# Scan stage: feed-forward work spread as one and a half halves per slot, down projection tile by tile, decays in two SBUF buffers

## The chip, the cores and the metric

The kernel runs on one core of a Trainium2 chip. The metric is the device time of one execution in microseconds (us). The unchanged kernel takes 1888.23 us, the median of three runs (1886.31 to 1891.99).

## The reference, cut to what matters

Four layers work on `x` of 4 x 512 x 512 (four sequences of 512 rows, width 512), all in fp32:

```
x = x + quantised_experts(layernorm(x), fw, ctx)          # front stage
x = x + ghost_ffn(layernorm(x))                           # scan stage, this change
x = x + selective_scan(ctx, z=layernorm(x))               # scan stage, this change
x = x + top8_of_32_experts(layernorm(x))                  # last stage

ghost_ffn(h):   g, u = h @ Wg.T, h @ Wu.T                 # 512 -> 1376, weights lut[idx]
                return (silu(g) * u) @ Wd.T               # 1376 -> 512
selective_scan: state = state * exp(dt * A) + (dt * u) * B   # along 512 steps, 16 states, 512 channels
                y = sum over states of state * C, + D * u
                return y * silu(z)
```

The scan itself reads only `ctx`; `z` is what joins it to the feed-forward.

## The kernel before, in words

The front stage forms the first layer, the weights `lut[idx]` and the scan's inputs (dt, du = dt * u, u, and the rows B and C) and stores them in DRAM. The last stage routes rows to experts. Between them lies the scan stage, in the function `mix_and_experts_block`, and the change is in it alone.

The scan stage has 64 slots (`g`): 4 sequences (`b`) of 16 slots (`l`), four slots for each of four groups of 128 channels (`k`), each slot with 4 of the 16 states. A slot does the following.

- POOL (`inputs_product`, L1438, issued one slot ahead): `st = B * du`, 128x2048. It waits until the products of the slot before the running one are done (`prod_ready`), that is, until the running slot has begun.
- ACT (`decay`, L1856): for each state `dA = exp(A * dt)`, 128x512. It writes one buffer, the PSUM bank `YY[:, 0, :]`, so that it waits for the scan before it (`scanned`).
- DVE (`scan`, L2150): `st = scan(dA, st)`, four times; (`products`, L2158): `st = st * C`, 128x1024, twice, after the third and the fourth scan.
- PE (`sum_states`, L1629): adds the states of a slot in PSUM by matmuls with the identity; the skip term `u * D` (ACT `skip_path`, L1872) joins at the end of a group, and ACT `copy_y` (L1880) takes the sum out.

Beside that runs the feed-forward of the same sequence in 22 halves (11 chunks of 128 hidden units by 2 halves of 256 rows). A half is: PE `up` (L1603, 2 x 12 matmuls in three fp32r parts, into `G`), ACT `tanh` (L1862), DVE `hidden` (L2132 and L2134, each with `G` in PSUM as one input), ACT `high_half` (L1868), DVE `low_half` (L2141), PE `down` (L1617, 6 matmuls of 512 columns, into `Dp`). `halves_of_slot` gives the first three slots of a sequence no half, slots 3, 4, 6 and 15 one, the others two; `down` comes two slots later, a whole half at a time, all of it held back around slot 6.

Around that lie, for each sequence: `moments(0)` and `aggregate` on DVE in slot 0, `scale_and_shift` on POOL (L1444 to L1447, four small operations) and `normalise` on ACT in slot 1, `rows_transposes` on PE and `rows_high` on ACT in slot 2, `rows_low` on DVE (L2171) in slot 3. The residual of the sequence before is added in slot 2 (L2165), its `z` is formed in slots 3 to 5 (`z_by_tanh` on POOL, L1452, 128x512, four times), `z_transposes` put it into `Dp` in slot 6, and `gated` (L2180) and `second_residual` (L2188) follow in slots 6 and 7.

Each engine runs its instructions in the order written in its loop over `g`. The SP queue holds all loads. `dt` and `du` have two buffers, `u` has two, the up weights two, the down weights three.

```
def scan(step):                       # DVE
    ...
    r = st[:, g % STBUF, n, :]
    nc.vector.tensor_tensor_scan(r, dA, r, 0.0, ALU.mult, ALU.add).then_inc(scanned, 1)
```

Of the kernel before, what the change touches and what calls it, by code (L numbers as in the profile page):

```python
# [6 lines left out]
P = 128  # L7
# [10 lines left out]
DC = D // P  # L18
# [861 lines left out]
NG = 4  # L880
# [5 lines left out]
FIRST_SLOT = 3  # L886
ONE_IN = (3, 4, 6, 15)
Z_SLOT = 6
UPW = 2 * D
# [53 lines left out]

def halves_of_slot(g):

    b, l = divmod(g, UNITS)
    if g < 0 or b >= NB or l < FIRST_SLOT:
        return []
    done = sum(1 if k in ONE_IN else 2 for k in range(FIRST_SLOT, l))
    return [HALVES * b + done + k for k in range(1 if l in ONE_IN else 2)]  # L950


def downs_of_slot(g):

    l = g % UNITS
    if l == Z_SLOT - 1:
        return []
    early = halves_of_slot(g - 3) if l == Z_SLOT else []
    return early + halves_of_slot(g - 2)


def mix_and_experts_block(nc, d, s, out, filled, w_out):
# [4 lines left out]
    with ExitStack() as ctx:  # L967
# [11 lines left out]
        state_at = ident_at + 2048  # L979
        weight_at = state_at + 94208  # L980
        half_at = weight_at + 45056
        row_at = half_at + 20480
# [12 lines left out]
        nmr = few("nmr", [P, 3, TT], F32)  # L995

# [28 lines left out]
        u = sb("u", [P, 2, S], F32)  # L1025
        sb = Place(nc, "moe_", half_at, row_at)
# [9 lines left out]
        sb = Place(nc, "moe_", row_at, small_at)  # L1036
# [32 lines left out]
        dA = YY[:, 0, :]  # L1069
        Y = YY[:, 1, :].rearrange("p (t n) -> p t n", t=TT)  # L1070
        T = G[:, :, :, :].rearrange("p q v n -> p q (v n)")

# [5 lines left out]
        u_in = [sem(f"u_in{i}") for i in range(2)]  # L1078
# [29 lines left out]
        yz_ready = sem("yz_ready")  # L1108
# [101 lines left out]
        def _(sp):  # L1210
# [10 lines left out]
            def load_u(b, c):  # L1221
                k = DC * b + c
                if k > 1:
                    sp.wait_ge(unit_done, GROUPS * (k - 1))
                sp.dma_start(u[:, k % 2, :], s["U"][b][:, c, :]).then_inc(u_in[k % 2], 16)
# [48 lines left out]
            load_b(0, 0)  # L1274
            load_c(0, 0)
            load_x(0)
# [11 lines left out]
            load_u(0, 1)  # L1288
            ups, downs = 2, 2
            for g in range(ALL):  # L1290
# [12 lines left out]
                if q == 1 and g > GROUPS and k + 1 < NB * DC:  # L1303
                    load_column((k + 1) // DC, (k + 1) % DC)
                    load_u((k + 1) // DC, (k + 1) % DC)
# [3 lines left out]
                while downs < NB * CH and downs < DNBUF or (  # L1309
                        downs < NB * CH and 2 * (downs - DNBUF) + 1 in downs_of_slot(g)):  # L1310
                    load_down(downs)
                    downs += 1
                if l == 10:
# [103 lines left out]
        def _(pool):  # L1417
# [80 lines left out]
            inputs_product(0)  # L1498
            for g in range(ALL):
                b, l = divmod(g, UNITS)  # L1500
                if l == 1:
                    scale_and_shift(0, b)
# [7 lines left out]
                if l == 9 and b > 0:  # L1510
# [54 lines left out]
        def _(pe):  # L1565
            pe.wait_ge(pool_made, 5)

            def rows_transposes(b):
                pe.wait_ge(norm_ready[0], TT * b + TT)
                if b > 0:  # L1570
                    pe.wait_ge(x2_ready, b)
                for c in range(DC):
                    for t in range(TT):
                        last = nc.tensor.transpose(Dp[:, c, t * P:(t + 1) * P], xn[:, t, c * P:(c + 1) * P], ident[:, :])
                    last.then_inc(xT_ready, 1)

            def z_transposes(b):
                pe.wait_ge(zz_ready, TT * b + TT)
                if b + 1 < NB:
                    pe.wait_ge(lo_ready, b + 2)  # L1580
                for t in range(TT):
                    for c in range(DC):
                        at = slice(t * P, (t + 1) * P)
                        nc.tensor.matmul(Dp[:, t, c * P:(c + 1) * P], xn[:, c, at], ident[:, :],
                                         is_transpose=True, start=(c == 0), stop=False)
                        last = nc.tensor.matmul(Dp[:, t, c * P:(c + 1) * P], xt[:, b % 2, c, at], ident[:, :],
                                                is_transpose=True, start=False, stop=(c == DC - 1))
                    last.then_inc(zT_ready, 1)

            def up(i):  # L1590
                b, h = divmod(i, HALVES)
                j, half = CH * b + h // 2, h % 2
                if h == 0:
                    pe.wait_ge(hi_ready, DC * b + DC)
                    pe.wait_ge(lo_ready, b + 1)
                pe.wait_ge(up_in[j % UPBUF], 16 * (j // UPBUF) + 16)
                if i > 1:
                    pe.wait_ge(h_ready, i - 1)
                cols = slice(half * HALF, (half + 1) * HALF)
                for v in range(2):  # L1600
# [4 lines left out]
                last.then_inc(gu_ready, 1)  # L1605

            def down(i):
# [3 lines left out]
                pe.wait_ge(dn_in[j % DNBUF], 16 * (j // DNBUF) + 16)  # L1611
                pe.wait_ge(hlo_ready, i + 1)
                if h == 0 and b > 0:
                    pe.wait_ge(yz_ready, b)
                for t in range(HT):
                    for n, (hid, part) in enumerate(((hhi, 0), (hhi, 1), (hlo, 0))):
                        last = nc.tensor.matmul(Dp[:, half * HT + t, :], hid[0:rows, i % HBUF, t * P:(t + 1) * P],  # L1617
                                                wdn[0:rows, j % DNBUF, part, :],
                                                start=(h // 2 == 0 and n == 0), stop=(h // 2 == CH - 1 and n == 2))
                last.then_inc(half_done, 1)  # L1620

            def sum_states(g, part):
# [10 lines left out]
                if q == GROUPS - 1:  # L1633
                    pe.wait_ge(ud_ready, k + 1)
                    for t in range(TT):
                        last = nc.tensor.matmul(Y[:, t, :], u[:, k % 2, t * P:(t + 1) * P], ident[:, :],
# [3 lines left out]
            for g in range(ALL + 2):  # L1640
                b, l = divmod(g, UNITS)
                ups, downs = halves_of_slot(g), downs_of_slot(g)
                if 0 < g <= ALL:
                    sum_states(g - 1, 1)
                if l == Z_SLOT and b > 0:
                    z_transposes(b - 1)
                if l != Z_SLOT:
                    for i in downs:
                        down(i)
                if l == 2:  # L1650
                    rows_transposes(b)
                for i in ups:
                    up(i)
                if g < ALL:
                    sum_states(g, 0)
                if l == Z_SLOT:
                    for i in downs:
                        down(i)
            def choice_transposes(b, t):
# [9 lines left out]
                else:  # L1669
                    pe.wait_ge(norm_ready[2], n + 1)  # L1670
                    if t == 0:
                        pe.wait_ge(yz_ready, NB)
# [43 lines left out]
            z_transposes(NB - 1)  # L1716
# [121 lines left out]
        def _(act):  # L1838
# [7 lines left out]
            def decay(step):  # L1846
# [23 lines left out]
            def skip_path(k):  # L1870
                act.wait_ge(u_in[k % 2], 16 * (k // 2) + 16)
                nc.scalar.activation(u[:, k % 2, :], u[:, k % 2, :], ACT.Copy,  # L1872
                                     scale=dskip[:, k % DC:k % DC + 1]).then_inc(ud_ready, 1)
# [17 lines left out]
            def rows_high(b, c):  # L1891
# [3 lines left out]
                nc.scalar.activation(xThi[:, c, :], Dp[:, c, :], ACT.Copy).then_inc(hi_ready, 1)  # L1895
# [96 lines left out]
            decay(0)  # L1992
            for g in range(ALL):
# [4 lines left out]
                def aside(t):  # L1998
                    if l == 1:
                        normalise(0, b, xt[:, b % 2, :, :], t)  # L2000
# [497 lines left out]
```

## Time and profile before

| | us |
|---|---|
| median of 3 runs | 1888.23 |
| the profiled execution, its own time | 1889.96 |
| its span, first to last instruction | 1888.2 |
| front stage, to the first scan | 532.7 |
| scan stage, first scan to the last product | 532.7 to 1178 |
| routing | 1178 to about 1250 |
| expert stage | about 1250 to 1888.2 |

An engine's busy time counts an instruction from its start to its end in the records, waiting inside the instruction included. "Idle before" is time in which an engine had no instruction running, and what ended it stands behind the arrow. The chain of waits in this profile reaches back over the last 20 us only and says nothing of the scan stage, so that the stage is read from the windows, the groups and the timeline.

### The profile page before, as it was taken

To read this page: it belongs to the slowest core of one execution; us is meant where nothing else is said; L and a number is where in the kernel's file an instruction comes from. 1 tells how busy PE (TensorE), PEld (TensorE's weight loads), DVE (VectorE), ACT (ScalarE), POOL (GpSimd) and SP (SyncE) were. 2 spreads that over 40 slices of the span, in tenths; PEclk is the share of its full clock that TensorE was granted. 3 is DMA by queue.
4 is the path that set the end of the run, shared out by engine and by line. 5 is a ranking of instruction groups with operands and counts; after the bars stand their busy time and mean duration, and the time that the engine had idled before them with its cause. 6 is when DMAs were issued, how large, how long until landed. Compare 5 with 4: busy or idle time off the path is not lost. (4 is left out here: it accounts for less than half of the span.)

```text
span 1888.2 us, 26253 instructions
## 1 busy us (share of the span) xinstructions
PE 1535.6 (81%) x9320; PEld 1311.2 (69%) x9328; DVE 1311.7 (69%) x1918; ACT 910.4 (48%) x1579; POOL 794.1 (42%) x477
## 2 busy tenths in 40 slices
PE   5858778676528987996898799647899999999895
PEld 3445355454428976895797699646789998989785
DVE  6677586786569999999999998624445555555452
ACT  3444546445234444345444444414556666666563
POOL 1010000010054456446555553367735766762555
PEclk9878788887759988997998899859999999999998
DMA  7988799985582591384369146359999999999875
GB/s 211 342 282 269 279 322 369 334 270 170 182 312 106 180 350 62 127 301 192 107 229 345 62 143 232 152 213 341 385 360 232 252 265 253 260 252 232 214 171 76
DMA packets 187941, 445.46 MB, mean 236 GB/s; under 512 B 41616, under 2 KB 43664, under 8 KB 177568
## 3 DMA queue, kind: packets, MB, share of 16 engines
q1 hardware_dynamic: 115040, 283.37, 44.3%
q0 software_dynamic: 31760, 74.48, 16.8%
q10 hardware_dynamic: 41008, 85.89, 12.6%
q8 instruction: 77, 1.26, 0.3%
q14 instruction: 56, 0.46, 0.1%
HBM read 246.77 MB, written 205.28 MB: 239 GB/s over the span
## 5 line engine op out<-in xcount | busy, mean ns | idle before, releaser
L1438 POOL TENSOR_TENSOR mix_st<-mix_Bb,mix_du 128x2048 f32<-128x2048 f32 x64 | 293.4, 4584 | 268.0 <-DVE mix_st L2158 255.5
L2150 DVE TENSOR_TENSOR_SCAN mix_st<-mix_YY,mix_st 128x512 f32<-128x512 f32 x256 | 311.7, 1218 | 46.6 <-POOL mix_st L1438 24.2
L1856 ACT ACTIVATE mix_YY<-mix_dt,mix_A 128x512 f32<-128x512 f32 x256 | 176.9, 691 | 275.0 <-DVE mix_st L2150 270.9
L1482 POOL DMA_INDIRECT out_x<-moe_ys,moe_meta x130 | 211.6, 1628 | 192.7 <-ACT moe_ys L1982 82.0
L1603 PE MATMUL mix_G<-mix_xThi,mix_wup 128*128 128x256 f32 x1408 | 271.4, 290 | 15.8 <-issue 14.9
L1603 PEld LDWEIGHTS mix_G<-mix_xThi,mix_wup 128*128 128x128 f32 x1408 | 230.3, 198 | 18.9 <-issue 17.5
L1764 PE MATMUL mix_Dp<-moe_xhi,moe_whi 128*128 128x288 f32 x768 | 233.4, 304 | 0.9 <-DVE moe_wlo L2254 0.8
L1764 PE MATMUL mix_Dp<-moe_xlo,moe_whi 128*128 128x288 f32 x768 | 227.5, 296 | 0.0
L1764 PE MATMUL mix_Dp<-moe_xhi,moe_wlo 128*128 128x288 f32 x768 | 227.5, 296 | 0.0
L1629 PE MATMUL mix_YY<-mix_ident,mix_st 128*128 128x128 f32 x1024 | 144.7, 296 | 89.7 <-DVE mix_st L2158 89.7
L2264 DVE TENSOR_TENSOR moe_xlo<-mix_G,moe_xhi 128x512 fp32r<-128x512 f32 (+1 forms) x160 | 102.0, 638 | 164.5 <-ACT moe_xhi L1945 161.4
L435 PE MATMUL front_L<-front_oh,front_pick 128*128 128x512 f32 x528 | 176.2, 471 | 43.7 <-ACT front_wst L582 27.0
L1603 PE MATMUL mix_G<-mix_xTlo,mix_wup 128*128 128x256 f32 x704 | 203.4, 289 | 0.0
L1629 PEld LDWEIGHTS mix_YY<-mix_ident,mix_st 128*128 128x128 f32 x1024 | 125.5, 152 | 103.6 <-DVE mix_st L2158 51.7
L742 DVE TENSOR_SCALAR front_oh<-front_idx,front_kcol 128x1536 fp32r<-128x1536 int32 x176 | 176.5, 1048 | 14.1 <-PE front_L L435 10.5
L435 PEld LDWEIGHTS front_L<-front_oh,front_pick 128*128 128x128 f32 x528 | 109.0, 219 | 92.6 <-DVE front_oh L742 41.2
L2158 DVE TENSOR_TENSOR mix_st<-mix_st,mix_Cb 128x1024 f32<-128x1024 f32 x128 | 160.2, 1251 | 1.1
L1464 POOL DMA_INDIRECT x_by_expert<-moe_XB,moe_where x128 | 130.7, 1021 | 63.6 <-issue 50.7
L1764 PEld LDWEIGHTS mix_Dp<-moe_xhi,moe_whi 128*128 128x128 f32 x768 | 145.6, 190 | 6.6 <-issue 2.5
L1764 PEld LDWEIGHTS mix_Dp<-moe_xlo,moe_whi 128*128 128x128 f32 x768 | 145.8, 190 | 2.3
L1764 PEld LDWEIGHTS mix_Dp<-moe_xhi,moe_wlo 128*128 128x128 f32 x768 | 145.3, 189 | 0.0
L2254 DVE TENSOR_TENSOR moe_wlo<-moe_raw,moe_whi 128x768 fp32r<-128x768 f32 (+1 forms) x96 | 100.2, 1045 | 63.6 <-ACT moe_whi L1934 63.6
(216 smaller groups left out, 3059.8 us busy)
## 6 DMA issues: line engine op xcount, KB each, us to landing
x_by_expert<-front_zeros ACTq DMA_DIRECT2D x16, 4480.0 KB, 23.4
mix_wup<-w_halves SPq DMA_DIRECT2D x44, 1024.0 KB, 5.6
moe_raw<-in_ew SPq DMA_DIRECT2D x32, 1280.0 KB, 8.3
moe_xt<-x_by_expert SPq DMA_DIRECT2D x128, 256.0 KB, 8.5
mix_wdn<-w_halves SPq DMA_DIRECT2D x44, 512.0 KB, 6.4
front_idx<-in_idx SPq DMA_DIRECT2D x44, 384.0 KB, 8.9
w_halves<-front_wst SPq DMA_DIRECT2D x44, 384.0 KB, 7.8
mix_Bb<-bc_rows SPq DMA_DIRECT2D x16, 1024.0 KB, 9.6
```

The costliest lines, as they stand in the source:

```text
L435: last = nc.tensor.matmul(L[:, n, :], pick[:, j, :, :].rearrange("p a n -> p (a n)"), oh[:, t % OH, n * S:(n + 1) * S], start=(j == 0), st ...
L742: nc.vector.tensor_scalar(oh[:, t % OH, :], idx[:, h % 2, :], kcol[:, j:j + 1], None, ALU.is_equal).then_inc(onehot_made, 1)
L1438: nc.gpsimd.tensor_tensor(st[:, g % STBUF, :, :], Bb[:, q, :, :], du[:, k % 2, :].unsqueeze(1).to_broadcast([P, NG, S]), ALU.mult).then_in ...
L1464: pool.indirect_dma_start(out=s["XG"], out_offset=bass.IndirectOffsetOnAxis(ap=where[:, i, k:k + 1], axis=0), in_=XB[:, i, :], in_offset=N ...
L1482: pool.indirect_dma_start(out=out_rows, out_offset=bass.IndirectOffsetOnAxis(ap=meta[0:rows, e % MBUF, j, 0:1].bitcast(U32), axis=0), in_= ...
L1603: last = nc.tensor.matmul(G[:, i % 2, v, :], wup[:, j % UPBUF, part, v * D + c * P:v * D + (c + 1) * P], x[:, c, cols], start=(n == 0), st ...
L1629: last = nc.tensor.matmul(Y[:, t, :], st[:, g % STBUF, n, t * P:(t + 1) * P], ident[:, :], is_transpose=True, start=(q == 0 and n == 0 and ...
L1764: last = nc.tensor.matmul(Dp[:, m % 4, 0:HALF_U], w[:, e % 2, at:at + P], x[:, e % 2, c, cols], start=(n == 0), stop=(n == len(steps) - 1))
L1856: nc.scalar.activation(dA, dt[:, k % 2, :], ACT.Exp, scale=A[:, c, m:m + 1]).then_inc(da_ready, 1)
L2150: nc.vector.tensor_tensor_scan(r, dA, r, 0.0, ALU.mult, ALU.add).then_inc(scanned, 1)
L2158: nc.vector.tensor_tensor(r, r, Cb[:, l % GROUPS, own, :], ALU.mult).then_inc(prod_ready, 1)
L2264: nc.vector.tensor_tensor(xlo[:, e % 2, :, at], T[:, n % 2, :].rearrange("p (c t) -> p c t", c=DC)[:, :, 0:rows], xhi[:, e % 2, :, at].bit ...
```

## The change

The decays get two SBUF buffers `dA[P, 2, S]` and ACT runs two steps ahead. The PSUM bank that they leave, called `stage`, is used for transposes, so that these no longer wait for `Dp`: the rows of a sequence are normalised in slots 12 to 14 of the sequence before and transposed in slot 0, and `z` goes through `stage` tile by tile in slots 6 to 8. The up projection starts in slot 1 and takes three quarters of a pair of slots evenly: one and a half halves a slot (`ups_of_slot`; a half's gate part and its up part may lie in two slots). The down projection goes in steps of one tile of 128 rows, three a slot (`DOWNS`). `u` has one buffer and is loaded in the first slot of its group; `skip_path` moves from the second slot of a group to the third.

```diff
+def ups_of_slot(g):
+    b, l = divmod(g, UNITS)
+    if g < 0 or b >= NB or l == 0:
+        return []
+    k = 3 * ((l - 1) // 2)
+    if l == UNITS - 1:
+        own = [(k, (0, 1))]
+    elif l % 2 == 1:
+        own = [(k, (0, 1)), (k + 1, (0,))]
+    else:
+        own = [(k + 1, (1,)), (k + 2, (0, 1))]
+    return [(HALVES * b + i, vs) for i, vs in own]
...
+def halves_of_slot(g):
+    return [i for i, vs in ups_of_slot(g) if 1 in vs]
+def downs_by_slot():
+    slots, ready = [], []
+    for g in range(NB * UNITS + 3):
+        ready += [(i, t) for i in halves_of_slot(g - 2) for t in range(HT)]
+        n = len(ready) if g > NB * UNITS else DOWN_STEPS
+        slots.append(ready[:n])
+        ready = ready[n:]
+    return slots
...
+        dA = few("dA", [P, 2, S], F32)
-        u = sb("u", [P, 2, S], F32)
+        u = sb("u", [P, S], F32)
-        dA = YY[:, 0, :]
+        stage = YY[:, 0, :]
...  SP
+                if k > 0:
+                    sp.wait_ge(unit_done, GROUPS * k)
+                sp.dma_start(u[:, :], s["U"][b][:, c, :]).then_inc(u_in, 16)
...
             load_b(0, 0)
+            load_x(0)
             load_c(0, 0)
-            load_x(0)
...  POOL
             inputs_product(0)
+            scale_and_shift(0, 0)
...
-                if l == 1:
-                    scale_and_shift(0, b)
+                if l == 13 and b + 1 < NB:
+                    scale_and_shift(0, b + 1)
...
-                if l == 9 and b > 0:
+                if l == 11 and b > 0:
                     scale_and_shift(2, b - 1)
...  PE, slot loop
                 if 0 < g <= ALL:
                     sum_states(g - 1, 1)
+                if l == 0 and b < NB:
+                    for c in range(DC - 1):
+                        rows_transposes(b, c)
+                if l == Z_SLOT and has_z:
+                    z_transposes(b - 1, 0)
+                for i, t in DOWNS[g]:
+                    down(i, t)
+                if l == 0 and b < NB:
+                    rows_transposes(b, DC - 1)
+                if l == Z_SLOT + 1 and has_z:
+                    z_transposes(b - 1, 2)
+                for i, vs in ups_of_slot(g):
+                    up(i, vs)
                 if g < ALL:
                     sum_states(g, 0)
...  ACT
-                if step > 0:
-                    act.wait_ge(scanned, step)
+                if step > 1:
+                    act.wait_ge(scanned, step - 1)
-                nc.scalar.activation(dA, dt[:, k % 2, :], ACT.Exp, scale=A[:, c, m:m + 1]).then_inc(da_ready, 1)
+                nc.scalar.activation(dA[:, step % 2, :], dt[:, k % 2, :], ACT.Exp, scale=A[:, c, m:m + 1]).then_inc(da_ready, 1)
...
             decay(0)
+            decay(1)
+            for t in range(TT):
+                normalise(0, 0, xt[:, 0, :, :], t)
...
+                    if l == 0:
+                        rows_high(b, t)
+                    if l == 14 and b + 1 < NB:
+                        normalise(0, b + 1, xt[:, (b + 1) % 2, :, :], t)
...  DVE
-                nc.vector.tensor_tensor_scan(r, dA, r, 0.0, ALU.mult, ALU.add).then_inc(scanned, 1)
+                nc.vector.tensor_tensor_scan(r, dA[:, step % 2, :], r, 0.0, ALU.mult, ALU.add).then_inc(scanned, 1)
...
+            dve.wait_ge(x_in[0], 16)
+            moments(0, xt[:, 0, :, :], range(TT))
+            aggregate(0)
```

The order on DVE within a slot stays: first scan, first `hidden`, second scan, second `hidden`, third scan, first products, fourth scan, `low_half`, second products. What lies between them by slot: `rows_low` 0 after the first scan of slot 0, 1 and 2 after its second; the residual in slot 2 as before; `gated` after the third scan in slot 6, after the first and the third in slot 7, after the first in slot 8; `second_residual` in slot 8; the moments of the next sequence's rows in slot 12, half after the first scan and half after the second.

## Rows read from the trace of the kernel before

**Rows 1.** The page, busy time of each engine and share of the span
```profile
PE 1535.6 (81%) x9320; PEld 1311.2 (69%) x9328; DVE 1311.7 (69%) x1918; ACT 910.4 (48%) x1579; POOL 794.1 (42%) x477
```

**Rows 2.** Windows: scan stage, four stretches in it. Window, length, busy time by engine, PE clock
```profile
532.70:1178.00 645.30, 552.13 (x3845) 513.28 (x3846) 602.50 (x777) 293.17 (x528) 340.90 (x119) 0.90 0.53 194
1060.00:1070.00 10.00, 7.11 (x59) 6.70 (x59) 8.83 (x10) 5.59 (x11) 8.38 (x4) 1.00 0.50 184
697.00:706.00 9.00, 5.53 (x22) 4.28 (x22) 7.38 (x8) 6.38 (x9) 4.94 (x2) 0.69 0.96 357
706.00:720.00 14.00, 8.48 (x40) 7.24 (x40) 13.93 (x22) 5.04 (x10) 7.28 (x6) 0.62 0.01 5
1150.00:1160.00 10.00, 10.00 (x76) 9.49 (x75) 8.85 (x13) 4.64 (x9) 4.57 (x2) 1.00 0.42 155
```

**Rows 3.** Groups, scan stage: line, count, busy us, mean ns, idle before and releaser
```profile
L2150 DVE TENSOR_TENSOR_SCAN mix_st<-mix_YY,mix_st 128x512 f32<-128x512 f32 x256 | 311.7, 1218 | 46.6 <-POOL mix_st L1438 24.2 <-ACT mix_YY L1856 21.9
L1438 POOL TENSOR_TENSOR mix_st<-mix_Bb,mix_du 128x2048 f32<-128x2048 f32 x64 | 293.4, 4584 | 268.0 <-DVE mix_st L2158 255.5 <-DMA mix_Bb<-bc_rows 11.7 <-issue 0.5
L2132 DVE SCALAR_TENSOR_TENSOR mix_th<-mix_th,mix_G 128x256 f32<-128x256 f32 x87 | 35.3, 406 | 16.1 <-ACT mix_th L1862 15.5
L1452 POOL TENSOR_TENSOR mix_xt<-mix_xt,mix_xn 128x512 f32<-128x512 f32 x12 | 21.0, 1773 | 0.0
L1445 POOL TENSOR_TENSOR mix_rstd<-mix_rstd,mix_power 128x4 f32<-128x4 f32 x10 | 13.3, 1326 | 0.8
```

**Rows 4.** Timeline of DVE, one slot of two halves: start, length
```profile
782.24 1.21 DVE L2150 TENSOR_TENSOR_SCAN mix_st<-mix_YY,mix_st 128x512 f32<-128x512 f32 x1
783.37 0.39 DVE L2132 SCALAR_TENSOR_TENSOR mix_th<-mix_th,mix_G 128x256 f32<-128x256 f32 x1
784.21 1.22 DVE L2150 TENSOR_TENSOR_SCAN mix_st<-mix_YY,mix_st 128x512 f32<-128x512 f32 x1
789.59 0.73 DVE L2141 TENSOR_TENSOR mix_hlo<-mix_hf,mix_hhi 128x256 fp32r<-128x256 f32 x2
790.24 1.21 DVE L2158 TENSOR_TENSOR mix_st<-mix_st,mix_Cb 128x1024 f32<-128x1024 f32 x1
791.37 1.21 DVE L2150 TENSOR_TENSOR_SCAN mix_st<-mix_YY,mix_st 128x512 f32<-128x512 f32 x1
```

**Rows 5.** Timeline of DVE, first slot
```profile
539.00 2.39 DVE L2158 TENSOR_TENSOR mix_st<-mix_st,mix_Cb 128x1024 f32<-128x1024 f32 x1
541.32 1.21 DVE L2150 TENSOR_TENSOR_SCAN mix_st<-mix_YY,mix_st 128x512 f32<-128x512 f32 x1
```

**Rows 6.** Timeline of POOL, first slot
```profile
535.81 4.50 POOL L1438 TENSOR_TENSOR mix_st<-mix_Bb,mix_du 128x2048 f32<-128x2048 f32 x1 [3.18 <-DMA mix_Bb<-bc_rows]
540.26 1.19 POOL L1444 TENSOR_TENSOR mix_rstd<-mix_mv,mix_eps_col 128x4 f32<-128x4 f32 x1
543.99 0.20 POOL L1447 TENSOR_TENSOR mix_nmr<-mix_zero,mix_nmr 128x4 f32<-128x4 f32 x1
```

**Rows 7.** Source lines: shortest, median and longest duration, ns
```profile
L2158 DVE TENSOR_TENSOR mix_st<-mix_st,mix_Cb x128: 1190/1215/2389, 539.0 to 1176.8; 128x1024 f32<-128x1024 f32 x128
L1438 POOL TENSOR_TENSOR mix_st<-mix_Bb,mix_du x64: 4493/4601/4627, 528.1 to 1157.7; 128x2048 f32<-128x2048 f32 x64
L1452 POOL TENSOR_TENSOR mix_xt<-mix_xt,mix_xn x12: 1282/1776/2262, 733.0 to 1071.8; 128x512 f32<-128x512 f32 x12
L742 DVE TENSOR_SCALAR front_oh<-front_idx,front_kcol x176: 986/1014/1820, 11.3 to 497.1; 128x1536 fp32r<-128x1536 int32 x176
```

**Rows 8.** Timeline of DVE: a product beside POOL's L1452, pairs of 128x512 operations, the end
```profile
743.00 2.09 DVE L2158 TENSOR_TENSOR mix_st<-mix_st,mix_Cb 128x1024 f32<-128x1024 f32 x1
752.70 1.26 DVE L2180 SCALAR_TENSOR_TENSOR mix_y<-mix_y,mix_Dp 128x512 f32<-128x512 f32 x2
764.22 1.27 DVE L2188 TENSOR_TENSOR mix_x<-mix_x,mix_y 128x512 f32<-128x512 f32 x2
1179.33 0.42 DVE L2132 SCALAR_TENSOR_TENSOR mix_th<-mix_th,mix_G 128x256 f32<-128x256 f32 x1 [1.32 <-ACT mix_th L1862]
```

More of the change, by code:

```diff
@@ L941, in __call__ @@
         return h
-def halves_of_slot(g):
[L946 to L950, printed above, removed]
-def downs_of_slot(g):
[L955 to L959, printed above, removed]
+def ups_of_slot(g):
[10 more added lines that the diff above has]
+    return [(HALVES * b + i, vs) for i, vs in own]
+def halves_of_slot(g):
+    return [i for i, vs in ups_of_slot(g) if 1 in vs]
[6 more added lines that the diff above has]
+        ready = ready[n:]
+    assert not ready
+    return slots
+DOWNS = downs_by_slot()
+def downs_of_slot(g):
+    return [i for i, t in DOWNS[g] if t == HT - 1]
 def mix_and_experts_block(nc, d, s, out, filled, w_out):
@@ L1312, in _ @@
                     downs += 1
+                if q == 0 and k > 0:
+                    load_u(b, c)
                 if l == 10:
@@ L1610, in down @@
                 rows = P if h // 2 < CH - 1 else LAST
[L1611 to L1620, printed above, removed]
+                if t == 0:
+                    pe.wait_ge(dn_in[j % DNBUF], 16 * (j // DNBUF) + 16)
+                    pe.wait_ge(hlo_ready, i + 1)
+                    if h == 0 and b > 0:
+                        pe.wait_ge(x2_ready, b)
+                for n, (hid, part) in enumerate(((hhi, 0), (hhi, 1), (hlo, 0))):
+                    last = nc.tensor.matmul(Dp[:, half * HT + t, :], hid[0:rows, i % HBUF, t * P:(t + 1) * P],
+                                            wdn[0:rows, j % DNBUF, part, :],
+                                            start=(h // 2 == 0 and n == 0), stop=(h // 2 == CH - 1 and n == 2))
+                if t == HT - 1:
+                    last.then_inc(half_done, 1)
             def sum_states(g, part):
@@ L1715, in _ @@
             ranks(0)
-            z_transposes(NB - 1)
+            for t in range(TT):
+                z_transposes(NB - 1, t)
             transposes_and_logits(2)
@@ L1992, in _ @@
             decay(0)
+            decay(1)
+            for t in range(TT):
+                normalise(0, 0, xt[:, 0, :, :], t)
             for g in range(ALL):
@@ L2024, in _ @@
                 aside(3)
-                decay(NG * g + 4)
-                if q == 1:
+                decay(NG * g + 5)
+                if q == 2:
                     skip_path(k)
-                if l == 2:
-                    for c in range(DC):
-                        rows_high(b, c)
             for i in halves_of_slot(ALL - 1):
@@ L2318, in _ @@
                     gated(b - 1, 0)
-                    gated(b - 1, 1)
                 if l == Z_SLOT + 1 and b > 0:
-                    second_residual(b - 1, 0)
-                    second_residual(b - 1, 1)
+                    gated(b - 1, 2)
+                if l == Z_SLOT + 4 and b > 0:
+                    dve.wait_ge(x3_ready, b)
+                    moments(2, x2, (0, 1))
+                if l == 12 and b + 1 < NB:
+                    aggregate(0)
                 products(g, 0)
                 scan(NG * g + 3)
+                if l == 0:
+                    rows_low(b, 3)
                 if l == 2 and b > 0:
@@ L2328, in _ @@
                 if l == Z_SLOT + 2 and b > 0:
-                    dve.wait_ge(x3_ready, b)
-                    moments(2, x2, range(TT))
+                    second_residual(b - 1, 2)
+                    second_residual(b - 1, 3)
+                if l == Z_SLOT + 4 and b > 0:
+                    moments(2, x2, (2, 3))
                     aggregate(2)
```

176 lines of the change are left out of this document (85 added, 91 removed).

## The prediction

> **What bounds the kernel now.** The page comes first [rows 1]: PE, with 81% of the span, looks like the bound, but that is a mean over stages. The windows give the scan stage by itself [rows 2]: of 645.3 us DVE is busy for 602.5, PE for 552.1 and POOL for 340.9, so that DVE bounds it and stands idle for 42.8 us. The groups say what that idle time is [rows 3]: 21.9 us until a decay from ACT is there, 16.1 us before `hidden` until ACT's tanh is there, hence until PE's up projection is. (The 24.2 us before the first scan lie ahead of the stage.) The timeline of a slot of two halves [rows 4] shows DVE without a gap for 791.37 - 782.24 = 9.13 us: a scan and a product each take up 1.13 us, a `hidden` 0.84, a `low_half` 0.325. Without its halves a slot is 9.13 - 2 x 1.165 = 6.80 us of DVE, with one and a half 8.55. Late in a sequence PE is full and DVE is busy 8.85 us in 10 [rows 2], so that a two-half slot takes 9.13 / 0.885 = 10.3 us there: PE bounds those slots and DVE the others.
>
> What the change is after is thus at most the 42.8 us. What it can cost is in the second row of [rows 3]: POOL's `inputs_product`, 64 times 4.58 us, begins just behind the last product of a slot and runs beside DVE's scans. The question is whether it still can.
>
> **Decays in SBUF.** The count of instructions doesn't change, but each of the 256 scans then has two inputs in SBUF. The nearest operations with that property are DVE's products. The one at 539.00 us took 2.39 us [rows 5] where 1.215 is the median [rows 7], beside a POOL product from 535.81 to 540.31 [rows 6]: counted back from its end it began at 540.18, 0.14 us before POOL's record ended. It had stood still until POOL was done. It goes the other way too: the 128x4 operation that POOL issued at 540.26 took 1.19 us, until that DVE product was over, where its like took 0.20 [rows 6]. `z_by_tanh` on POOL does the same: the product at 743.00 took 2.09 us [rows 8], and L1452 itself lies between 1.28 and 2.26 us [rows 7]. In the front stage a 1.01 us operation grows to 1.82 us beside a POOL operation [rows 7]. Scans with the decay in PSUM do nothing of the kind: POOL's product is 4.49 to 4.63 us with three of them beside it, and a scan's mean is 1218 ns [rows 3, 7]. So whole instructions of DVE and POOL exclude each other where DVE has two SBUF inputs. No row shows a scan with two; below, its price lies between nothing and all that POOL holds. I take all, by the row that has the same two inputs.
>
> The Trainium skill (SBUF — State Buffer, Who interferes with whom) says that a DVE instruction with two SBUF inputs contends with a GpSimd instruction that reads SBUF, the later one standing still until the earlier ends, and that one with at most one SBUF input doesn't. The rows above agree for the products; for the scan the rule speaks against this change.
>
> The order in a slot, then: the first scan starts at once, POOL's product is issued some 0.25 us later and waits for its end; POOL then has the port for its 4.5 us. Beside it DVE can do only what has an input in PSUM or a single one: the first `hidden` and the asides before the second scan. The second scan waits. POOL's hold, as DVE feels it, is 4.50 less the 0.14 at its end and the 0.08 by which DVE's instructions overlap anyway, 4.3 us (bounds 4.2 to 4.6). The terms:
>
> - 62 holds in the stage (of 64, the first is ahead of it; the second falls where DVE waits for ACT, below): 62 x 4.3 = +266.6.
> - `hidden` beside it in 59 slots (not in slot 0 of the first sequence, nor in any slot 1, where no half was formed): 59 x 0.84 = -49.6. Were this cover gone, it would cost all of that.
> - 22 asides before a second scan (4 `rows_low`, 6 residuals, 6 `gated`, 6 moments), each 1.26 - 0.67 = 0.59 us by the pairs in [rows 8]: -13.0.
> - The 12 L1452: each 1.28 long, holds 1.0, and lies between scans, 3 of them beside a second `hidden`: 12.0 - 2.5 = +9.5. What they and the like cost today goes, 128 x (1.251 - 1.215) = -4.6 (the mean is that of 160.2 us over 128 products).
> - The 10 sets of `scale_and_shift`: 0.9 us for the L1445 in each, and each takes turns with DVE's instructions, so that POOL's product behind it comes one scan later and may miss the `hidden`. Between 0 and 33 us, I take 1.5 us a set: +15.
>
> **Decays two steps ahead, even halves.** With two buffers a decay is ready before its scan, and one and a half halves are 8.55 us of DVE. On PE the half work is at least four fifths of 10.3 us (60 of 76 matmuls, the wider ones), so that a quarter of it less leaves 7.7 to 8.2 us, under DVE's time. The idle 42.8 us go but for about 5: in slot 0 the `rows_low` of column 2 stands behind a decay, a copy of `hhi`, `copy_y` and its own `rows_high` on ACT, 1.5 us late, three or four times. -38. But with slots of 8.55 - 0.84 + 4.3 = 12.0 us this gain is all that the spreading is worth; nothing of it can shorten the wait for POOL.
>
> The SBUF source itself: pairs of 512-element operations take 1.26 us with a PSUM input (L2180) and 1.27 with two in SBUF (L2188) [rows 8], so that I take the scan's own time as unchanged, with 0.01 x 256 = 3 us either way. ACT's write to SBUF has DVE's whole slot to hide in.
>
> The Trainium skill (VectorE: DVE Perf Modes, The TRN2 errata) gives a fixed 120 cycles for a PSUM source and 58 for an SBUF one at 0.96 GHz; by it a scan would be 65 ns shorter and the sum 17 us less, an estimate. The two pairs don't show such a difference, and the measurement decides.
>
> **Queues.** SP: `load_u` waits in the first slot of a group for the units of the group before; behind it stand only loads for later slots, and `skip_path` asks for it two slots later. POOL has no DMA in the stage. ACT: at the start four `normalise` (0.8 us each) and the first `rows_high`, behind transposes on a cold PE, stand in front of the third decay, so that the third scan waits; the moments that stood in that slot are done before it. +4 (bounds 0 to 8). PE: waits for tiles of `z` one at a time, behind which up projections stand that have 3 us of room.
>
> **The end.** DVE's last `hidden` waited 1.32 us for a late PE [rows 8]; PE is not late any more, and `gated` takes the last `z` tile by tile. -3 together. The expert stage is untouched.
>
> **Sum.** 266.6 - 49.6 - 13.0 + 9.5 - 4.6 + 15 - 38 + 4 - 3 = +186.9 us on the profiled execution's 1889.96, that is 2077; that execution lies 1.7 us above the median of the runs, so 2075 us. The stage grows from 645 to some 831 us.
>
> **Bounds.** If all that doesn't need the port hides beside POOL, the stage is the port's own time: scans 289, products 145, `low_half` 29, `second_residual` 7, POOL 266.6 + 12 + 9 = 288, together 758 us, so 2001 us. If nothing hides and all idle time stays: 602.5 - 4.6 + 288 + 33 + 43 = 962 us, 2205 us. The order in the slot is written out and fixes most of it, so I expect 25 us either way.
>
> **Rivals.**
> - *A scan with two SBUF inputs passes POOL freely*, the other side. For it: it takes two cycles an element (1.13 us for 512, as long as a product of 1024), so it may fetch both inputs in some other manner; no row shows one. Against it: every other kind of DVE instruction with such inputs stood still, `front_oh` too. Then DVE's 602.5 us plus some 8 idle, +4 and -3: 1889.96 - 34 - 1.7 = 1854 us. Chance 0.12.
> - *The port is shared within an instruction*, since a scan leaves every other cycle: half the price, +95 us, 1985 us. Against it: products at one element a cycle were shut out to the end. 0.03.
> - *The forecast, and PE's clock falls too.* Slots of 12.0 us hold 8.2 us of PE, 68%. At 71% busy in 10 us the granted clock was 1.00, at 61% of a stretch 0.69 and 0.62 [rows 2]. At the lower level (1.2 GHz) a slot's PE work is 16.4 us, 4.4 more than the slot; were a quarter of the slots so, 16 x 4.4 = 70 us: 2145 us. A PE that is then always busy should get the clock back. 0.06.
>
> **Chances.** The forecast 0.79, the others as above. Faster 0.12, slower 0.87, within 0.3% 0.01 (5.7 us, what a measurement of this kernel can tell from no change). The range for 8 in 10 lies on one side: 2015 to 2150 us; it leaves out the free scan, the shared port and the ends of the forecast's own spread.
>
> **What would show it.** Every second scan of a slot some 4.6 us long in the records instead of 1.22, the mean scan near 2.0; DVE busy nearly throughout while its pace falls; L1438 near 5.5 us, waiting inside for the first scan; slots of 12.0 us; ACT's decays never the releaser of DVE. If scans stay at 1.22 us and L1438 at 4.6, the first rival holds and the prediction is wrong. If the second scan's length varies between slots, the lock doesn't go to the one that waits, as I assume.

## The result, and the profile after it

The changed kernel takes 2067.8 us (median of 4 runs, 2065.26 to 2070.05) against 1890.1 us (1886.31 to 1891.99) for the one before: a ratio of 1.095, 95% interval 1.092 to 1.097. The forecast was 2075 us. The profiled execution took 2069.99 us, with a span of 2068.1 us, 180.0 us more than the profiled execution of before.

Busy time of each engine and share of the span, from the page, the line that answers to [rows 1]:
```profile
PE 1596.6 (77%) x9320; PEld 1349.5 (65%) x9328; DVE 1511.9 (73%) x1918; ACT 910.3 (44%) x1579; POOL 846.6 (41%) x477
```

The same number of instructions, and DVE is "busy" 200 us longer. The window of the scan stage answers to the first line of [rows 2]; its columns are the window, its length, busy time (and instructions) of PE, PEld, DVE, ACT and POOL, the granted PE clock, the DMA share and GB/s:
```profile
535.20:1357.00 821.80, 609.29 (x3858) 549.93 (x3858) 799.03 (x771) 292.81 (x528) 394.12 (x119) 0.87 0.43 153
```

The stage went from 645.3 to 822.4 us (first scan to the end of the last product), and DVE's busy share in it from 93 to 97%: read by busy time, the engine would seem to be full of work. The groups by line in the scan stage answer to [rows 3] (DVE and POOL; count, busy us, mean ns, idle before):
```profile
L2197 DVE TENSOR_TENSOR_SCAN mix_st<-mix_dA,mix_st 128x512 f32<-128x512 f32 x256 | 518.5, 2034 | 0.2
L2205 DVE TENSOR_TENSOR mix_st<-mix_st,mix_Cb 128x1024 f32<-128x1024 f32 x128 | 160.9, 1257 | 0.6
...
L1467 POOL TENSOR_TENSOR mix_st<-mix_Bb,mix_du 128x2048 f32<-128x2048 f32 x64 | 336.4, 5257 | 381.9 <-DVE mix_st L2205 373.3 <-DMA mix_Bb<-bc_rows 8.6
L1481 POOL TENSOR_TENSOR mix_xt<-mix_xt,mix_xn 128x512 f32<-128x512 f32 x12 | 26.3, 2211 | 0.0
L1474 POOL TENSOR_TENSOR mix_rstd<-mix_rstd,mix_power 128x4 f32<-128x4 f32 x10 | 15.0, 1503 | 0.8
```

A scan's mean went from 1218 to 2034 ns, and the products stayed where they were. A mean of 2034 hides two kinds of scan. The scan line by its shortest, median and longest duration (ns):
```profile
L2197 DVE TENSOR_TENSOR_SCAN mix_st<-mix_dA,mix_st x256: 1192/1217/5536, 535.2 to 1354.6; 128x512 f32<-128x512 f32 x128
```

The median has not moved: it was 1216 in the kernel before. The timeline shows which scans carry the mean; first DVE (start, length), one slot of two halves, the place of [rows 4], then POOL beside it:
```profile
719.95 1.21 DVE L2197 TENSOR_TENSOR_SCAN mix_st<-mix_dA,mix_st 128x512 f32<-128x512 f32 x1
721.09 0.39 DVE L2179 SCALAR_TENSOR_TENSOR mix_th<-mix_th,mix_G 128x256 f32<-128x256 f32 x1
721.51 0.42 DVE L2181 SCALAR_TENSOR_TENSOR mix_hf<-mix_th,mix_G 128x256 f32<-128x256 f32 x1
721.85 4.77 DVE L2197 TENSOR_TENSOR_SCAN mix_st<-mix_dA,mix_st 128x512 f32<-128x512 f32 x1
726.54 0.39 DVE L2179 SCALAR_TENSOR_TENSOR mix_th<-mix_th,mix_G 128x256 f32<-128x256 f32 x1
726.97 0.42 DVE L2181 SCALAR_TENSOR_TENSOR mix_hf<-mix_th,mix_G 128x256 f32<-128x256 f32 x1
727.30 1.22 DVE L2197 TENSOR_TENSOR_SCAN mix_st<-mix_dA,mix_st 128x512 f32<-128x512 f32 x1
...
732.48 1.22 DVE L2197 TENSOR_TENSOR_SCAN mix_st<-mix_dA,mix_st 128x512 f32<-128x512 f32 x1
```
```profile
720.20 5.34 POOL L1467 TENSOR_TENSOR mix_st<-mix_Bb,mix_du 128x2048 f32<-128x2048 f32 x1 [6.07 <-DVE mix_st L2205]
```

POOL's product is issued at 720.20, while the first scan runs, and its record is 5.34 us long where 4.6 was its length before: it waits inside its record until the scan is over at 721.16, and then holds until 725.54. The second scan is issued at 721.85, waits inside its own record, and does its 1.22 us after that. It ends at 726.62, which is 1.08 us after POOL. `hidden`, with one input in PSUM, ran beside POOL at its usual length. The slot is 732.48 - 719.95 = 12.53 us where it was 9.13 [rows 4]. Of the 64 second scans 62 wait so, and each of them ends 1.08 or 1.09 us after POOL's product; the other two, in the first slot and the last, have none beside them. First and fourth scans have a mean of 1.215 us, third ones 1.27.

### The profile page after: what moved, and what is told of

Read it like the earlier page. It is cut to its first block and busy times, and to the rows that moved or that the text cites. A ratio compares the mean times of both kernels' runs of the same rounds, so it can differ in the third digit from the quotient of the medians.

```text
span 2068.1 us, 26251 instructions
## 1 busy us (share of the span) xinstructions
PE 1596.6 (77%) x9320; PEld 1349.5 (65%) x9328; DVE 1511.9 (73%) x1918; ACT 910.3 (44%) x1579; POOL 846.6 (41%) x477
## 5 line engine op out<-in xcount | busy, mean ns | idle before, releaser
L2197 DVE TENSOR_TENSOR_SCAN mix_st<-mix_dA,mix_st 128x512 f32<-128x512 f32 x256 | 518.5, 2034 | 0.2
L1467 POOL TENSOR_TENSOR mix_st<-mix_Bb,mix_du 128x2048 f32<-128x2048 f32 x64 | 336.4, 5257 | 381.9 <-DVE mix_st L2205 373.3
L1902 ACT ACTIVATE mix_dA<-mix_dt,mix_A 128x512 f32<-128x512 f32 x256 | 184.8, 722 | 503.4 <-DVE mix_st L2197 498.3
L1669 PE MATMUL mix_YY<-mix_ident,mix_st 128*128 128x128 f32 x1024 | 179.4, 332 | 198.1 <-DVE mix_st L2205 198.0
L1669 PEld LDWEIGHTS mix_YY<-mix_ident,mix_st 128*128 128x128 f32 x1024 | 142.4, 169 | 226.2 <-DVE mix_st L2205 188.6
```

The lines of the kernel that those rows point to most:

```text
L1467: nc.gpsimd.tensor_tensor(st[:, g % STBUF, :, :], Bb[:, q, :, :], du[:, k % 2, :].unsqueeze(1).to_broadcast([P, NG, S]), ALU.mult).then_in ...
L1669: last = nc.tensor.matmul(Y[:, t, :], st[:, g % STBUF, n, t * P:(t + 1) * P], ident[:, :], is_transpose=True, start=(q == 0 and n == 0 and ...
L1902: nc.scalar.activation(dA[:, step % 2, :], dt[:, k % 2, :], ACT.Exp, scale=A[:, c, m:m + 1]).then_inc(da_ready, 1)
L2197: nc.vector.tensor_tensor_scan(r, dA[:, step % 2, :], r, 0.0, ALU.mult, ALU.add).then_inc(scanned, 1)
```

## The experiments

The theory: a scan with both inputs in SBUF and a POOL instruction that reads SBUF exclude each other for the whole instruction, once a slot. Against it stand these: the order of the halves and of the down projection costs the time; the lock falls on any POOL instruction that touches SBUF; it falls only on one with two inputs; it is a slower rate in the scan and not a lock. Ratios below are to the kernel before, run on the same chip.

**One part alone: the decays in SBUF, in one buffer, and nothing else of the change** (on the kernel before).
```diff
-        state_at = ident_at + 2048
+        state_at = ident_at + 3456
+        dA = few("dA", [P, S], F32)
-        dA = YY[:, 0, :]
-  nc.scalar.activation(dA, dt[:, k % 2, :], ACT.Exp, ...)
+  nc.scalar.activation(dA[:, :], dt[:, k % 2, :], ACT.Exp, ...)
-  nc.vector.tensor_tensor_scan(r, dA, r, 0.0, ...)
+  nc.vector.tensor_tensor_scan(r, dA[:, :], r, 0.0, ...)
```


> The kernel before with one edit: the decay is written to one SBUF buffer and no longer to the PSUM bank; schedule, waits and the single buffer stay. Port theory (a POOL product with SBUF inputs and a DVE scan with two SBUF inputs exclude each other): 63 holds of 4.3 us, less 51 first `hidden` of 0.84 and 22 asides of 0.59 beside them, plus some 15 for the small POOL operations, less some 22 of the waits for tanh and for decays that the longer slots cover: +208 us, 2098 us (2080 to 2115), second scans of some 4.8 us, L1438 near 5.3 us. Rival, the slowdown comes from the new spread of the feed-forward or from the moved transposes and not from the decays' place: 1890 us, scans at 1.22 us.

Measured: 2083.7 us (2081.93 to 2085.53), ratio 1.104 (1.102 to 1.107). One slot on DVE, and POOL's line by groups:
```profile
655.60 1.21 DVE L2150 TENSOR_TENSOR_SCAN mix_st<-mix_dA,mix_st 128x512 f32<-128x512 f32 x1
...
657.60 4.72 DVE L2150 TENSOR_TENSOR_SCAN mix_st<-mix_dA,mix_st 128x512 f32<-128x512 f32 x1
662.25 0.39 DVE L2132 SCALAR_TENSOR_TENSOR mix_th<-mix_th,mix_G 128x256 f32<-128x256 f32 x1
662.67 0.42 DVE L2134 SCALAR_TENSOR_TENSOR mix_hf<-mix_th,mix_G 128x256 f32<-128x256 f32 x1
663.11 1.22 DVE L2150 TENSOR_TENSOR_SCAN mix_st<-mix_dA,mix_st 128x512 f32<-128x512 f32 x1
```
```profile
L1438 POOL TENSOR_TENSOR mix_st<-mix_Bb,mix_du 128x2048 f32<-128x2048 f32 x63 | 331.2, 5257 | 387.5 <-DVE mix_st L2158 384.6 <-DMA mix_Bb<-bc_rows 3.0
```
The place of the decays alone costs more than the whole change does, 14 us less than expected but within the range given. The stage takes 842.8 us here and 822.4 in the changed kernel, so the order of the halves, the steps of one tile and the second buffer together give back 20 us of it. (The two medians, 2083.7 and 2067.8 us, lie 16 us apart, but they come from different series, in which the kernel before took 1887.1 and 1890.1.) The first rival falls.

**POOL writes the states and reads nothing** (on the changed kernel; it leaves out the term dt*u*B, so that the states stay zero).
```diff
-  nc.gpsimd.tensor_tensor(st[:, g % STBUF, :, :], Bb[:, q, :, :], du..., ALU.mult)
+  nc.gpsimd.memset(st[:, g % STBUF, :, :], 0.0)
```


> The changed kernel with POOL's product replaced by a memset of the same 128x2048 tile (leaves out dt*u*B, so the scan's states are zero); all waits stay. POOL then writes SBUF and reads nothing there. Theory that the shared thing is a read port: scans fall to 1.22 us, the scan stage to DVE's own 602 us and some 10 of idle time, 1860 us (1848 to 1872). Rival, any POOL instruction shuts DVE out: a memset of 128x2048 is some 2.1 us by the 0.525 us of a 128x512 one, so second scans still wait about 1.1 us more than a `hidden` covers, 1925 us.

Measured: 1857.6 us (1856.17 to 1859.1), ratio 0.985 (0.982 to 0.987). Its scan line by durations, POOL's group, and three scans on DVE, the second of them beside a memset from 651.23 to 653.04:
```profile
L2195 DVE TENSOR_TENSOR_SCAN mix_st<-mix_dA,mix_st x256: 1191/1216/2259, 531.7 to 1143.6; 128x512 f32<-128x512 f32 x128
```
```profile
L1467 POOL MEMSET mix_st<- 128x2048 f32 x63 | 114.0, 1809 | 374.3 <-DVE mix_st L2203 374.3
```
```profile
650.09 1.21 DVE L2195 TENSOR_TENSOR_SCAN mix_st<-mix_dA,mix_st 128x512 f32<-128x512 f32 x1
...
651.98 1.22 DVE L2195 TENSOR_TENSOR_SCAN mix_st<-mix_dA,mix_st 128x512 f32<-128x512 f32 x1
...
659.06 1.22 DVE L2195 TENSOR_TENSOR_SCAN mix_st<-mix_dA,mix_st 128x512 f32<-128x512 f32 x1
```
The memset takes 1.81 us and the scans beside it 1.22: neither waits for the other, so writing alone does not exclude a scan. (The longest, 2.26 us, stands beside `z_by_tanh`.) It also shows what the rest of the change could bring with the wait gone: slots of 8.97 us and a stage of 614.9 us instead of 645.3.

**Half the reading** (on the changed kernel; states 2 and 3 of each slot are set to zero, their inputs left out).
```diff
+  nc.gpsimd.memset(st[:, g % STBUF, HN:NG, :], 0.0)
+  nc.gpsimd.tensor_tensor(st[:, g % STBUF, 0:HN, :], Bb[:, q, 0:HN, :], du..., ALU.mult)
```


> The changed kernel with POOL's product for two of the four states of a slot (128x1024) and a memset for the other two (leaves out half of dt*u*B). Lock for a whole instruction: the hold is 2.15 us, the `hidden` of 0.84 beside it covers as much as before, so second scans take 1.22 + 1.3 = 2.5 us (3.4 in slot 1 of a sequence) and the price of the lock falls from 204 to 75 us: 1939 us (1925 to 1950). Rival, DVE is slowed in proportion to the time that POOL works beside it: half the price, 102 us, 1966 us, and each scan a little longer, not the second alone.

Measured: 1935.5 us (1934.52 to 1936.56), ratio 1.026 (1.024 to 1.028). POOL's two lines by groups; then, on DVE, the second scan of a slot, and the second and the third of a slot 13 with POOL's product beside them:
```profile
L1468 POOL TENSOR_TENSOR mix_st<-mix_Bb,mix_du 128x1024 f32<-128x1024 f32 x63 | 159.1, 2525 | 0.0
...
L1467 POOL MEMSET mix_st<- 128x1024 f32 x63 | 60.0, 952 | 360.8 <-DVE mix_st L2206 360.8
```
```profile
647.91 2.72 DVE L2198 TENSOR_TENSOR_SCAN mix_st<-mix_dA,mix_st 128x512 f32<-128x512 f32 x1
...
669.33 1.22 DVE L2198 TENSOR_TENSOR_SCAN mix_st<-mix_dA,mix_st 128x512 f32<-128x512 f32 x1
...
671.23 2.58 DVE L2198 TENSOR_TENSOR_SCAN mix_st<-mix_dA,mix_st 128x512 f32<-128x512 f32 x1
```
```profile
669.48 3.25 POOL L1468 TENSOR_TENSOR mix_st<-mix_Bb,mix_du 128x1024 f32<-128x1024 f32 x1
```
The product now stands behind a memset and is issued later. In most slots it is still ahead of the second scan, which then takes 2.72 us for the 2.5 expected. In ten slots (1, 3 and 13 of the sequences) it is issued behind the second scan: that one takes 1.2 us, POOL waits for it inside its own record (3.25 us for 2.40), and the third scan waits. So what waits is decided by the order of issue, and no particular scan is slow.

Without any reading the stage is 614.9 us, with half 694.3, with all 822.4: +79 and +128 us. The first half costs less because the 0.76 us of a `hidden` lie beside the lock in either case. In the slots 1, which have no `hidden` to hide anything, a slot takes 6.94 us with no reading, 9.08 with half and 11.26 with all: holds of 2.14 and 4.32 us. A lock as long as POOL's reading instruction gives this; a fixed price for each switch between the engines would not. The rival of a slowdown in proportion was expected at 1966 us, 30 more than measured.

**More cover: both `hidden` before the second scan** (on the changed kernel).
```diff
-                for i in formed[:1]:
+                for i in formed:
                     hidden(i)
...
-                for i in formed[1:]:
-                    hidden(i)
```


> The changed kernel with both `hidden` of a slot ahead of the second scan, where only the first was. Nothing is added or taken away. Lock theory: in the 28 slots with two halves 0.84 us more of DVE's work, with one input in PSUM, lie beside POOL's hold: 28 x 0.84 = 23.5 us less, 2044 us, ratio to the changed kernel 0.989; second scans there 3.9 us and not 4.8. Rival, DVE work costs the same beside POOL as elsewhere: 2068 us, no change.

Measured: 2045.9 us (2042.64 to 2048.02), ratio to the kernel before 1.085 (1.083 to 1.087); 2044 was expected. The stage takes 803.9 us instead of 822.4. DVE, one slot (its last line holds two scans):
```profile
663.04 1.21 DVE L2197 TENSOR_TENSOR_SCAN mix_st<-mix_dA,mix_st 128x512 f32<-128x512 f32 x1
...
665.31 0.42 DVE L2179 SCALAR_TENSOR_TENSOR mix_th<-mix_th,mix_G 128x256 f32<-128x256 f32 x1 [0.29 <-ACT mix_th L1908]
665.77 0.42 DVE L2181 SCALAR_TENSOR_TENSOR mix_hf<-mix_th,mix_G 128x256 f32<-128x256 f32 x1
666.11 4.76 DVE L2197 TENSOR_TENSOR_SCAN mix_st<-mix_dA,mix_st 128x512 f32<-128x512 f32 x2
670.79 1.19 DVE L2205 TENSOR_TENSOR mix_st<-mix_st,mix_Cb 128x1024 f32<-128x1024 f32 x1
```
The two scans take 4.76 us, so the second takes 4.76 - 1.13 = 3.63 instead of the 4.8 of such a slot in the changed kernel: the moved `hidden` (0.76) and its wait (0.3) went under the lock. The slot takes 11.8 us for 12.56. A scan that is slow in itself would not get shorter by what stands ahead of it; one that waits for POOL's end does. The rival of a slower rate falls.

**One SBUF input on POOL** (on the changed kernel; the factor dt*u is left out).
```diff
+  nc.gpsimd.tensor_copy(st[:, g % STBUF, :, :], Bb[:, q, :, :])
```


> The changed kernel with POOL's product replaced by a copy of B, 128x2048, that is one SBUF input on POOL in place of two (leaves out the factor dt*u). If reading SBUF at all is what excludes DVE's scan, second scans still wait for the copy's whole length L less about 0.3 and less the `hidden` beside it: with L between 1.8 us (the memset of the same size in the last experiment) and 4.5 us (the product) the time is 1858 + 62 x (L - 0.3) - 50 - 13 + 10, that is 1898 to 2065 us, and L1467 lies about 0.85 us above L in the records, waiting for the first scan. Rival, POOL must take both reads of a two-input operation through the port and a single one leaves room: 1858 us, as with the memset.

Measured: 3881.05 us (3878.31 to 3883.79), ratio 2.05 (2.05 to 2.06). This whole time says nothing on the question and is a mistake of design: without the factor the values send more rows to an expert than its unit holds, and the last stage runs its path for the overflow. The scan stage lies ahead of that and can be read: 665.2 us against the memset's 614.9, 50 more; the expected sum with the copy's own 1.89 us for L gives 46. POOL's group in it, and a second scan (of a slot 13; in the others it takes 2.08 us beside one `hidden`):
```profile
L1467 POOL COPY mix_st<-mix_Bb 128x2048 f32<-128x2048 f32 x63 | 162.8, 2584 | 380.8 <-DVE mix_st L2203 380.8
```
```profile
664.43 2.21 DVE L2195 TENSOR_TENSOR_SCAN mix_st<-mix_dA,mix_st 128x512 f32<-128x512 f32 x1
```
In the slots 1 the hold is bare: 8.59 us with the copy against 6.94 with the memset, so 1.65 us for a copy whose shortest record is 1.89. One SBUF input on POOL's side is enough.

**A kernel with the even halves and the decays back in PSUM.** With the cause settled, the rest of the change can be had without it. PSUM has no room left for the transposes of rows and `z`; they go through the banks of `G` in slots in which no up projection writes there (slots 0 and 6, in the first sequence 2), and the up projections are spread over the others in parts of a quarter of a chunk:
```diff
+PARTS = [[0, 0, 0, 3, 4, 3, 3, 4, 3, 3, 4, 3, 4, 4, 4, 2],
+         [0, 3, 3, 3, 3, 2, 0, 4, 4, 3, 3, 3, 4, 3, 4, 2]]
-        dA = few("dA", [P, 2, S], F32)
+        dA = YY[:, 0, :]
-            return stage if c in (0, DC - 1) else T[:, c - 1, :]
+            return T[:, c % 2, :]
```


> A version meant to keep what the change gives and to drop what it costs: decays back in the one PSUM bank with one buffer (scans with one SBUF input), the rows of a sequence and z transposed through the two banks of `G` in slots without an up projection (0 and 6; 0 to 2 in the first sequence), the up projection in 44 parts spread over the other slots as 3 or 4 each, down projection by tiles. Port theory: no scan waits for POOL, L1438's like at 4.6 us; DVE's 602 us of the stage, some 10 us of gaps before a decay that the single buffer leaves (slots with one half or none), some 6 in the slots 0, some 10 in the first sequence, whose 13 slots for the up projection stay bound by PE: stage 630 us against 645, 1873 us, ratio 0.992 (0.985 to 0.998). Rival, the spread itself is worth nothing once a decay has one buffer again: ratio 1.000.

Measured: 1890.5 us (1884.88 to 1894.15), ratio 1.000 (0.999 to 1.002): a miss by 17 us. The stage takes 647.5 us, with 43.8 us idle on DVE. The waits that ate the gain, all in the second sequence: on DVE in slot 0, on PE while DVE is in slot 13, and on DVE in slot 14:
```profile
691.26 0.69 DVE L2229 TENSOR_TENSOR mix_xTlo<-mix_G,mix_xThi 128x512 fp32r<-128x512 f32 x1 [1.96 <-ACT mix_xThi L1952]
...
696.28 0.69 DVE L2229 TENSOR_TENSOR mix_xTlo<-mix_G,mix_xThi 128x512 fp32r<-128x512 f32 x1 [1.21 <-ACT mix_xThi L1952]
```
```profile
824.29 0.55 PE L1652 MATMUL mix_G<-mix_xThi,mix_wup 128*128 128x256 f32 x1 [3.57 <-DVE mix_hf L2192]
```
```profile
834.38 0.42 DVE L2190 SCALAR_TENSOR_TENSOR mix_th<-mix_th,mix_G 128x256 f32<-128x256 f32 x1 [1.87 <-ACT mix_th L1920]
```
A slot of four parts that begins in the middle of a half needs a bank of `G` which DVE frees only one slot later: PE stands for 3.57 us and is then late for a slot or two. And the rows' transposes, copies and `rows_low` follow each other in slot 0.

**The same, with four parts only where a half begins, and the rows spread over slots 15, 0 and 1.**
```diff
-PARTS = [[0, 0, 0, 3, 4, 3, 3, 4, 3, 3, 4, 3, 4, 4, 4, 2],
-         [0, 3, 3, 3, 3, 2, 0, 4, 4, 3, 3, 3, 4, 3, 4, 2]]
+PARTS = [[0, 0, 0, 4, 4, 3, 3, 4, 3, 3, 4, 3, 3, 4, 4, 2],
+         [0, 3, 3, 3, 3, 2, 0, 4, 4, 3, 3, 4, 3, 3, 4, 2]]
+                nb, nl = divmod(g + 1, UNITS)
+                if nb < NB and nl == rows_slot(nb):
+                    rows_transposes(nb, 0)
+                if l == 1 and b > 0:
+                    rows_low(b, 2)
```


> The last version (decays in PSUM, even up projection) with its three new waits mended: parts of the up projection placed so that none needs a bank of `G` whose `hidden` comes only a slot later (slots of four parts begin with a whole half), the first column of the rows transposed at the end of the slot before, and `rows_low` of columns 2 and 3 moved to slot 1, where they fill gaps before a decay. The last version's stage was 645.6 us with 42 us idle, 3.5 us of it in each slot 0, 3 to 5 in slots 12 to 14. Expected: some 25 us of the 42 go, stage 622 us, 1868 us, ratio 0.988 (0.983 to 0.996). Rival, the idle time only moves on to ACT's decays and tanh, since one decay buffer ties DVE to ACT in every slot: ratio 1.000 (0.997 to 1.003).

Measured: **1867.0 us** (1866.32 to 1870.28), ratio 0.989 (0.987 to 0.991), 1.1% faster than the kernel before, as expected (1868). Window of its stage, and its scans and POOL's product by groups:
```profile
531.50:1155.00 623.50, 541.53 (x3855) 502.27 (x3856) 601.19 (x777) 293.12 (x529) 337.15 (x120) 0.94 0.55 202
```
```profile
L2210 DVE TENSOR_TENSOR_SCAN mix_st<-mix_YY,mix_st 128x512 f32<-128x512 f32 x256 | 312.0, 1219 | 41.9 <-POOL mix_st L1476 24.3 <-ACT mix_YY L1916 16.9
```
```profile
L1476 POOL TENSOR_TENSOR mix_st<-mix_Bb,mix_du 128x2048 f32<-128x2048 f32 x64 | 294.1, 4596 | 250.4 <-DVE mix_st L2218 238.0 <-DMA mix_Bb<-bc_rows 11.8 <-issue 0.5
```
Scan and product have the lengths of [rows 3] again, the late slots of two halves take 9.14 us instead of 10.25, and idle time in the stage is half of what it was. The idea of spreading the halves was good for 21 us of the stage; what it was tied to cost ten times that.

## Why the prediction was right, step by step

- *The lock.* As forecast, on the second scan, 62 times. In the slots 1, where no `hidden` lies beside it, that scan is 5.52 us long: 5.52 - 1.22 = 4.30 us of hold, the price taken. All second scans together are 205.6 us longer than 1.22 each; the three terms for them, 266.6 - 49.6 - 13.0, make 204.0. Two small errors cancel in that: a `hidden` beside the lock covers 0.75 us and not 0.84, some 5 us over all, and in the three later slots 0 DVE's wait for `rows_high` lies beside the lock too, so that the second scan takes 1.55 to 1.96 us where the terms gave 4.1, some 7 us. Slots with nothing but their halves take 11.41 us with one and 12.56 with two, 11.98 in the mean, where 12.0 was forecast.
- *`z_by_tanh`.* Third scans are 3.6 us longer and the products 0.8: 4.4 us for the forecast 9.5 - 4.6 = 4.9.
- *`scale_and_shift`.* The term mis-sized: +15 us, of which under 2 us are left. The 205.6 us above hold them already: where a set lies ahead of POOL's product, the second scan takes 5.2 us in slots 3 and 4.9 in slots 13 instead of 4.8, three times each. That POOL's small operations take their turns in time that the lock costs anyway was not tried by itself. The middle of "between 0 and 33" was a guess, and the lower end was right.
- *Idle time.* Gaps between DVE's records in the stage went from 42.8 to 22.8 us, -20. Some of what two buffers remove is not a gap in the records: behind `hidden` the next scan now starts 0.338 us after L2181 (median), where it was 0.412 after L2134. That is 72 times 0.075 us, -5.4, and I had counted it as `hidden`'s own time (0.84; it is 0.76). A gap behind a scan also ate its overlap of 0.08 us, some -5 more. In all about -30 for the -38 forecast. What stayed is the first slot's 7.2 us and some 4 us in each later slot 0; of the latter I had expected 1.5. The first slot had a term of its own, +4 for a third scan behind a late decay: it takes 16.50 us instead of 11.05, and the wait is 6.51 us for ACT's `rows_high`, ahead of the second scan. In a later slot 0, start, length and wait:
```profile
736.96 0.69 DVE L2218 TENSOR_TENSOR mix_xTlo<-mix_YY,mix_xThi 128x512 fp32r<-128x512 f32 x1 [2.50 <-ACT mix_xThi L1940]
...
741.18 0.69 DVE L2218 TENSOR_TENSOR mix_xTlo<-mix_G,mix_xThi 128x512 fp32r<-128x512 f32 x1 [1.48 <-ACT mix_xThi L1940]
```
- *Start.* The first scan is at 535.2 us instead of 532.7. DVE waits there until 532.42 us for the load of x, and four experiments with the same order had the first scan at 531.1 to 533.9: it varies from run to run and is not a term. The moments that were moved ahead of the stage take 2.6 us out of it.
- *The end.* The -3 did not show: from the last product's end to the end of the span it is 710.5 us, before 710.2. `hidden` no longer waits 1.3 us there, and the residual begins 5.8 us after the last product instead of 7.2, but the last stage as a whole ends no sooner. In the other profiles whose last stage does the same work that stretch takes 705.6 to 711.2 us, so that 3 us can't be seen in it. The residual's start, length and wait:
```profile
1363.35 1.29 DVE L2212 TENSOR_TENSOR mix_x<-mix_xt,mix_Dp 128x512 f32<-128x512 f32 x2 [4.07 <-PE mix_Dp L1656]
```
- *Scans from SBUF.* First scans have a mean of 1.215 us with the decay in SBUF and 1.214 with it in PSUM. The shorter start for an SBUF source that the Trainium skill gives (VectorE: DVE Perf Modes, The TRN2 errata) is not seen in a scan; the trace decides.
- *Rivals.* "The scan passes freely" is what the memset run shows for a POOL that doesn't read; for one that does it is wrong. Of what the prediction held against it, `front_oh` is weak: it is a TENSOR_SCALAR with one tensor and a column of 128 numbers as inputs, and shows a wait beside POOL but not two such inputs. "The clock falls too" did not come: the granted clock of the stage is 0.87 for 0.90 before. In its lowest 50 us (950 to 1000) it is 0.73, and DVE is busy for 48.3 of them.

Together: 210 for scans and products, -30, -2.6, +2.5 at the start and +0.3 at the end make 180 us, as measured. The sum had 186.9: the `scale_and_shift` term is over by 15, and the idle, start and end terms (-38 + 4 - 3) promised 7 too much. So part of the closeness of 2075 to 2067.8 is two errors of opposite sign, which is luck. The hold of 4.30 us, on which the forecast stands, is not.

The rule that the lock rests on stands in the Trainium skill (SBUF — State Buffer, Who interferes with whom) for DVE instructions with two SBUF inputs against a GpSimd instruction that reads SBUF, "not with one that only writes it". Every part of it now has a run: two inputs in SBUF 4.30 us of hold, decay in PSUM none, POOL with one input 1.65 in a shorter instruction, POOL writing only none.

## What to carry to other kernels

Before an operand of a DVE instruction is moved from PSUM to SBUF, look for what POOL does beside it: a second SBUF input turns overlap into turns, and the price is POOL's reading time less what DVE can do with at most one SBUF input. Such a wait stands inside the records, as busy time, so compare the shortest, median and longest duration of a line, and the distance between slots, not the busy share. If the order can't be changed, put the work that needs no port right behind POOL's issue: one `hidden` a slot moved there gave 18.5 us of the stage (22 between the medians, which come from different series).

## What was not expected of the hardware

- DVE records of neighbouring instructions overlap by 0.08 us when nothing is waited for. Where they merely touch, a short wait is hidden: the slots of two halves, 9.13 us with "no gap", held two waits of 0.075 us, and took 8.97 us where they were gone (the memset run). That they are waits for the decay is read from the buffers: a scan starts 0.41 to 0.44 us after the second instruction of the `hidden` ahead of it in the four kernels with one decay buffer, and 0.34 in the five with two (medians).
- The lock goes to the side that waits as soon as the other's instruction is over: second scans of slots with one `hidden` ahead of them and nothing else are 4.74 to 4.83 us long, but for slots 3 and 13, where POOL's small operations come first, and not one of them got the port ahead of POOL.
- ACT's decay takes 722 ns into SBUF and 691 into PSUM, for the same 128x512 elements; DVE's first scans take 1.215 us from SBUF and 1.214 from PSUM.
- On POOL 2048 elements a partition take 4.5 us as a product, 1.9 as a copy at the shortest, 1.81 as a memset.
